# Rotating the residual instead of the weights ahead of the last feed-forward of a two-layer transformer

## The chip, the cores and the metric

The kernel runs on all 8 cores of one Trainium2 chip. The time is the device time in microseconds of the slowest core. Two cores share one of the four sequences: both compute the whole first layer for its 256 tokens, and in the second attention each computes the queries, and from there on everything, for its own 128 tokens. No core talks to another.

## What is computed

Two layers, each a pre-norm attention and a pre-norm feed-forward with residuals, width 256, 256 tokens, all in fp32:

```python
x = x + L0_attn(layernorm(x))     # 16 heads of 128, softmax, causal mask, W_O
x = x + L0_ffn(layernorm(x))      # weights rounded to fp8: silu(x @ gate * gs) * (x @ up * us) @ down * ds
x = x + L1_attn(layernorm(x))     # one head of 256, with a second softmax and a tanh bias from its first half
x = x + L1_ffn(layernorm(x))

def L1_ffn(x):                    # fwht is the normalised Walsh-Hadamard transform
    x = fwht(x * SU_ug) / 64
    x_up = x @ W_up.T * (Wscale_up * 64)
    x_gate = x @ W_gate.T * (Wscale_gate * 64)
    x = fwht(silu(x_gate) * x_up * SU_dp) / 64        # 1024 wide
    return x @ W_down.T * (Wscale_dp * 64)

def layernorm(x): return (x - mean(x)) / sqrt(var(x) + 1e-5)
```

## The kernel before

The whole program is one hand-ordered instruction stream for each engine, tied together by semaphores; nothing is scheduled automatically. An operand of the first layer's products is kept as two fp32r parts (hi, lo), and a product is three matmuls. ScalarE makes hi with a copy, VectorE or GpSimd makes lo with a subtraction.

**Stages.** (1) 16 heads in 8 pairs p = 0 to 7. For each pair TensorE projects q, k, v (`proj_tile`), makes the scores, turns the softmax (`turn`), applies it (`attend`) and adds the output projection (`project`). VectorE takes the maxima with the mask (L1054), ScalarE the exponentials (L796), GpSimd divides (L1311); for the first head of the last pair VectorE divides (L1179). In the free places VectorE rounds the fp8 weights (`fp8_next`). (2) Second norm. Its statistics and its inverse root are a chain of ten small VectorE steps (`ln_scale`, L1000 to L1022) and a last one that applies them (L1026). TensorE then turns the normed tokens (L411). (3) First feed-forward: `gate_up(c)` and `down(c-3)` for c = 0 to 5 (L585, L384). (4) Third norm, second attention. (5) Fourth norm, second feed-forward: `gate_up1(c)` and `down1(c-3)` for c = 0 to 7 (L714, L384), then the last sum (L1285) and the store.

**The Hadamard transforms.** Before the second feed-forward both are folded into its weights. For the 256-wide one TensorE multiplies the eight 512-column tiles of `ug` by the 128x128 matrix `had` (`rotate_ug`, L517) and ScalarE copies each result back over `ug` (`ug_out`, L742). Tile 0 is done in the last pair, tiles 1 to 4 while VectorE works on the second norm, tile 5 between `down(3)` and `down(4)`, tiles 6 and 7 in the third norm. The remaining factor of 2 and the signs are put into `xs`: after the turn of the fourth norm's result `normed3` (L700) ScalarE makes `xs[0]` (L742), and VectorE two sums of it with the other half (L1273). For the 1024-wide one GpSimd makes three `butterfly` passes of two instructions over `wd_a`/`wd_b` (L1322, L1323): pass 0 stands inside the loop of the pairs, ahead of the division of the very last head, and passes 1 and 2 wait for the second norm. GpSimd then multiplies `wd_b` by a row (L1385), TensorE rotates it (`rotate_wd`, L511) in the fourth norm, ScalarE copies it out (`wd_out`) and splits it (`wd_high`), and GpSimd makes the low parts `wd_lo` (L1291, written `wqkv_lo<-wd_a` in the trace).

**Other work in the gaps.** The products `wvp` and `bvp` of the value and output weights follow the last `rotate_ug`. `keep_warm(bank, n)` issues n matmuls of ones (L404) whose result nobody reads. `fp8_top(i)` (L1096) takes the maximum of one tile of the rounded weights for an overflow flag that the last sum adds; the nine of them stand in the second attention and in the fourth norm. In the third norm, TensorE builds this core's own normed tokens by eight matmuls with `own_ident`, while GpSimd picks this core's rows of the residual (L1370, L1373, L1375), scales `k_cam` (L1379) and multiplies `wd_b`.

**Order.** Each engine runs its instructions strictly in the order written, so an instruction that waits holds all behind it. All loads are issued by SyncE in the first seven pairs.

Of the kernel before, what the change touches and what calls it, by code (L numbers as in the profile page):

```python
# [24 lines left out]
P = 128  # L25
# [3 lines left out]
KC = D // P  # L29
# [8 lines left out]
WARM_LN2, WARM_LN3, WARM_LN4 = 1, 1, 2  # L38
# [8 lines left out]
UG_TILES = KC * 2 * I1 // 512  # L47
# [26 lines left out]
def build_program(nc, x_in, qkv_in, wo_in, q8_in, l1w_in, ug_in, wd_in, mats_in, vecs_in, rows_in, out):  # L74
    with ExitStack() as ctx:
# [92 lines left out]
        normed3 = sb("normed3", [P, D])  # L168
        xs = sb("xs", [P, 1 + KC, P])
        own_ident = sb("own_ident", [P, NT, P])  # L170
# [16 lines left out]
        bank_ug = [bank_s[1], bank_z, bank_t] + bank_pj + [bank_t, bank_z, bank_pj[0]]  # L187
        bank_wd = [bank_t, bank_o] + bank_pj
# [27 lines left out]
        ug_cols = ug[:, :, :, :, :].rearrange("p k c g m -> p (k c g m)")  # L216
# [68 lines left out]
        ug_ready = sem("ug_ready")  # L285
        ug_done = sem("ug_done")
# [23 lines left out]
        exp1_done = sem("exp1_done")  # L310
        norm1_done = sem("norm1_done")
# [9 lines left out]
        ln4_done = sem("ln4_done")  # L321
        ln4t_ready = sem("ln4t_ready")
# [6 lines left out]
        first_done = sem("first_done")  # L329
# [51 lines left out]
        def _(pe):  # L381
# [127 lines left out]
            def rotate_wd(n):  # L509
                pe.wait_ge(bfly, 4 + n)  # L510
# [5 lines left out]
            def rotate_ug(n):  # L516
                nc.tensor.matmul(bank_ug[n][:, :], had[:, :], ug_cols[:, n * 512:(n + 1) * 512],  # L517
                                 start=True, stop=True).then_inc(ug_ready, 1)
# [47 lines left out]
            for n in range(1, 5):  # L566
                rotate_ug(n)
            pe.wait_ge(ug_done, 1)
# [3 lines left out]
            def gate_up(c):  # L572
                if c >= 4:
                    pe.wait_ge(fused_done, c - 3)
                elif c == 0:
                    pe.wait_ge(ug_done, 5)
                elif c == 3:
                    pe.wait_ge(q8_step, 2 * Q8_STEPS)
# [37 lines left out]
            for n in range(6, UG_TILES):  # L616
                rotate_ug(n)

            pe.wait_ge(loaded_l1w, 16)
            for n in range(KC):  # L620
                mm = products(bank_pj[1][:, n * D:(n + 1) * D], [
                    (l1w[:, 4, k, n * P:(n + 1) * P], l1w[:, 3, k, :]) for k in range(KC)], start=n == 0, stop=n == 1)
            mm.then_inc(wvp_ready, 1)
            pe.wait_ge(ug_done, 6)
            pe.wait_ge(own_done, 1)
            products(bank_t[:, 0:D], [(bv_wide[:, k, :], l1w[:, 3, k, :]) for k in range(KC)])\
                .then_inc(wvp_ready, 1)
# [7 lines left out]
            pe.wait_ge(ug_done, UG_TILES)  # L635
            pe.wait_ge(wvp_done, 2)
# [8 lines left out]

            pe.wait_ge(xt_done, KC)
            k_tile(0)
            pe.wait_ge(xt_own_done, 1)
            q_tile(0)
            q_tile(1)  # L650
# [4 lines left out]
            for t in range(NT):  # L655
                mm = products(bank_z[:, t * P:(t + 1) * P], [
                    (xt[:, k, t * P:(t + 1) * P], l1w[:, 2, k, 0:P]) for k in range(KC)], start=t == 0, stop=t == 1)
            mm.then_inc(v_ready, 1)
# [36 lines left out]
            for n in range(WD_TILES - 1):  # L695
                rotate_wd(n)
            keep_warm(bank_z, WARM_LN4)
            pe.wait_ge(ln4_done, 1)
            for k in range(KC):
                mm = nc.tensor.transpose(bank_s[k][:, 0:P], normed3[:, k * P:(k + 1) * P], ident[:, :])  # L700
            mm.then_inc(ln4t_ready, 1)
            rotate_wd(WD_TILES - 1)

            def gate_up1(c):
                if c >= 4:
                    pe.wait_ge(hid1_done, c - 3)
                elif c == 2:
                    pe.wait_ge(wd_done, WD_TILES)
                bank = bank_gu1[c % 4]
                for k in range(KC):  # L710
                    if c == 0:
                        pe.wait_ge(xs_done, k + 1)
                    for g in range(2):
                        mm = nc.tensor.matmul(bank[:, g * P:(g + 1) * P], ug[:, k, c, g, :], xs[:, 1 + k, :],  # L714
# [3 lines left out]
            def down1(c):  # L718
# [4 lines left out]
                else:  # L723
                    pe.wait_ge(hid1_done, c + 1)
                    pairs = [(hid1[:, c, :], wd[:, c, :])]
# [12 lines left out]
        def _(act):  # L738
# [72 lines left out]
            def ug_out(n):  # L811
                act.wait_ge(ug_ready, n + 1)
                copy(ug_cols[:, n * 512:(n + 1) * 512], bank_ug[n][:, :]).then_inc(ug_done, 1)

# [58 lines left out]
            ug_out(0)  # L873
# [5 lines left out]

            for n in range(1, 5):  # L880
                ug_out(n)
# [15 lines left out]
            for n in range(5, UG_TILES):  # L897
                ug_out(n)
            act.wait_ge(wvp_ready, 1)
# [560 lines left out]
```

## Time and profile before

| | us |
|---|---|
| median of 3 runs | 138.59 (138.47, 138.59, 151.12) |
| the profiled execution, its own time | 137.92 |
| span of its slowest core (core 4), first to last instruction | 136.1 |
| spans of the eight cores | 133.6 to 136.1 |
| TensorE busy on core 4 | 125.6 |
| VectorE, ScalarE, GpSimd busy | 91.2, 88.9, 80.8 |

The spans are those of one execution. Times within it are counted from the span's start. The last 1.8 us of the profiled execution's own time lie outside the span.

### The profile page before, as it was taken

The page shows a single profiled execution, that of the slowest core. Times are in us where ns is not written, and L with a number is a line of the kernel's source. Part 1 is how long each engine was busy: PE and PEld are TensorE (multiplying, and loading weights), DVE is VectorE, ACT ScalarE, POOL GpSimd, SP SyncE. Part 2 cuts the span into 40 slices and gives each one's busy share as a digit, 9 for nine tenths or more (in the row PEclk, how much of TensorE's full clock was granted, in tenths as well). Part 3 has the DMA queues.
Part 4 walks back from the last instruction along what each step waited for, and adds up shares of the span by engine and source line. Part 5 has one row for each costly group of instructions (what it writes and reads, how often), then busy time and mean ns, then how long its engine had stood idle before and what let it go on. Part 6 is the DMA issues. An engine that isn't in the chain of part 4 may idle for free.

```text
span 136.1 us, 2617 instructions; the slowest of 8 cores (133.6 to 136.1 us)
## 1 busy us (share of the span) xinstructions
PE 125.6 (92%) x878; PEld 109.4 (80%) x878; DVE 91.2 (67%) x297; ACT 88.9 (65%) x242; POOL 80.8 (59%) x89
## 2 busy tenths in 40 slices
PE   5939499999999999999999989989999999899992
PEld 2429499989999999999999968739977976538990
DVE  2722565787778969789787585665749569595741
ACT  3152765899898898888967476575574433788540
POOL 0082972769898778496689983039960796007300
PEclk9999869999999999999999999999999999999999
DMA  3899999950799999950200000000000000000001
GB/s 101 171 269 323 353 284 368 335 194 8 246 284 270 323 306 342 336 217 5 77 2 2 0 0 5 0 0 0 0 5 0 0 0 0 0 0 0 7 0 39
DMA packets 4477, 16.57 MB, mean 122 GB/s; under 512 B 624, under 2 KB 1392, under 8 KB 3824
## 3 DMA queue, kind: packets, MB, share of 16 engines
q1 hardware_dynamic: 4464, 16.41, 38.4%
q8 instruction: 7, 0.11, 0.3%
q14 instruction: 6, 0.05, 0.1%
HBM read 16.28 MB, written 0.13 MB: 121 GB/s over the span
## 4 chain that ended last, share of the span: by engine, by line
PE 73%; DVE 8%; DMA 6%; ACT 4%; POOL 3%; SPq 2%; issue 2%; POOLq 0%; DVEq 0%
PE bank_pj L384 23%; PE bank_o L384 13%; DMA qkv_raw<-in_qkv 6%; PE bank_s L384 6%; PE bank_t L463 4%; PE bank_z L384 4%; PE bank_s L452 3%; PE bank_pj L585 3%; PE bank_pj L714 3%; PE bank_m L384 2%; POOL wqkv_lo L1291 2%; PE bank_z L479 2%; PE bank_z L714 2%; PE bank_m L714 1%; PE bank_pj L664 1%
## 5 line engine op out<-in xcount | busy, mean ns | idle before, releaser
L1291 POOL TENSOR_TENSOR wqkv_lo<-qkv_raw,wqkv_hi 128x512 fp32r<-128x512 f32 x24 | 30.4, 1289 | 16.7 <-ACT wqkv_hi L742 16.7
L384 PE MATMUL bank_pj<-xt_hi,wqkv_hi 128*128 128x256 f32 x64 | 19.0, 304 | 2.3 <-ACT xt_hi L742 2.3
L742 ACT ACTIVATE wqkv_hi<-qkv_raw 128x512 fp32r<-128x512 f32 x24 | 14.4, 624 | 6.6 <-DMA qkv_raw<-in_qkv 6.6
L796 ACT ACTIVATE prob<-prob,nbias 128x128 f32<-128x128 f32 (+1 forms) x32 | 14.2, 447 | 5.8 <-DVE nbias L1054 5.8
L384 PE MATMUL bank_pj<-xt_hi,wqkv_lo 128*128 128x256 f32 x64 | 17.9, 287 | 0.0
L384 PE MATMUL bank_pj<-xt_lo,wqkv_hi 128*128 128x256 f32 x64 | 17.9, 287 | 0.0
L1311 POOL TENSOR_SCALAR probn<-prob,rinv 128x128 f32<-128x128 f32 (+1 forms) x30 | 12.5, 428 | 6.8 <-DVE rinv L1062 6.6
L384 PEld LDWEIGHTS bank_pj<-xt_hi,wqkv_hi 128*128 128x128 f32 x64 | 12.4, 197 | 2.5 <-ACT wqkv_hi L742 2.5
L1054 DVE CUSTOM_DVE_ANT_0 prob<-bank_s,mask_f 128x128 f32<-128x128 f32 (+1 forms) x32 | 10.1, 356 | 6.2 <-PE bank_s L384 6.2
L384 PEld LDWEIGHTS bank_pj<-xt_lo,wqkv_hi 128*128 128x128 f32 x64 | 12.4, 196 | 0.0
L384 PEld LDWEIGHTS bank_pj<-xt_hi,wqkv_lo 128*128 128x128 f32 x64 | 12.2, 194 | 0.0
L1291 POOL TENSOR_TENSOR wo_lo<-wo_raw,wo_hi 128x512 fp32r<-128x512 f32 x8 | 10.3, 1292 | 0.0
L987 DVE TENSOR_TENSOR k_lo<-bank_pj,k_hi 128x512 fp32r<-128x512 f32 (+1 forms) x10 | 6.4, 637 | 5.1 <-ACT k_hi L742 5.0
L1291 POOL TENSOR_TENSOR wqkv_lo<-wd_a,wqkv_hi 128x512 fp32r<-128x512 f32 x3 | 3.8, 1275 | 9.2 <-ACT wqkv_hi L742 9.2
L452 PE MATMUL bank_s<-k_first,q_first 128*128 128x128 f32 x32 | 7.2, 309 | 1.7 <-DVE k_first L1037 1.7
L742 ACT ACTIVATE pt_hi<-bank_t 128x256 fp32r<-128x256 f32 x15 | 5.7, 378 | 4.0 <-PE bank_t L463 4.0
L463 PE MATMUL bank_t<-ident,probn 128*128 128x128 f32 x45 | 7.5, 275 | 0.8 <-DVE probn L1179 0.5
L384 PE MATMUL bank_o<-wo_hi,z_hi 128*128 128x256 f32 x28 | 8.1, 289 | 0.0
L987 DVE TENSOR_TENSOR pt_lo<-bank_t,pt_hi 128x256 fp32r<-128x256 f32 x15 | 6.3, 419 | 2.7 <-ACT pt_late L742 2.6
L384 PE MATMUL bank_pj<-wqkv_hi,xt_hi 128*128 128x256 f32 x28 | 8.0, 285 | 0.0
L384 PE MATMUL bank_o<-wo_hi,z_lo 128*128 128x256 f32 x28 | 7.9, 283 | 0.0
L384 PE MATMUL bank_pj<-wqkv_hi,xt_lo 128*128 128x256 f32 x28 | 7.9, 283 | 0.0
(269 smaller groups left out, 413.4 us busy)
## 6 DMA issues: line engine op xcount, KB each, us to landing
qkv_raw<-in_qkv SPq DMA_DIRECT2D x7, 768.0 KB, 13.6
q_raw<-in_q SPq DMA_DIRECT2D x2, 1152.0 KB, 12.3
wo_raw<-in_wo SPq DMA_DIRECT2D x8, 256.0 KB, 7.6
ug<-in_ug SPq DMA_DIRECT2D x1, 2048.0 KB, 12.0
l1w<-in_l1w SPq DMA_DIRECT2D x1, 1280.0 KB, 12.7
wd_a<-in_wd SPq DMA_DIRECT2D x1, 1024.0 KB, 13.7
qkv_raw<-in_qkv SPq DMA_DIRECT2D x3, 256.0 KB, 5.0
rows<-in_rows SPq DMA_DIRECT2D x1, 512.0 KB, 14.1
```

The source lines that it names most:

```text
L384: mm = nc.tensor.matmul(dst, lhs, rhs, start=start and n == 0, stop=stop and n == len(pairs) - 1)
L452: nc.tensor.matmul(bank[:, 0:P], q_first[:, slot, h, :], k_first[:, slot, h, :], start=True, stop=False)
L463: mm = nc.tensor.transpose(bank_turn(u)[:, n * P:(n + 1) * P], probn[:, u % 2, n * P:(n + 1) * P], ident[:, :])
L479: mm = nc.tensor.matmul(bank[:, z0 + P:z0 + SEQ], v_late[:, p % 2, h, :], pt_late[:, u % 2, :], start=False, stop=h == 1 or last)
L585: mm = nc.tensor.matmul(bank[:, g * SEQ:(g + 1) * SEQ], w[:, k, c, :], x[:, k, :], start=n == 0 and k == 0 and g == 0, stop=n == 1 and k = ...
L714: mm = nc.tensor.matmul(bank[:, g * P:(g + 1) * P], ug[:, k, c, g, :], xs[:, 1 + k, :], start=k == 0 and g == 0, stop=k == KC - 1 and g == 1)
L742: return nc.scalar.activation(dst, src, ACT.Copy, **kw)
L796: a = nc.scalar.activation(prob[:, u % 2, cs], prob[:, u % 2, cs], ACT.Exp, bias=nbias[:, u, qt:qt + 1], scale=-1.0, accum_out=rsum[:, u, ...
L987: return nc.vector.tensor_tensor(dst, src, f32(hi), ALU.subtract)
L1054: a = nc.vector.tensor_tensor_reduce(prob[:, u % 2, cs], bank_s[u % 2][:, cs], mask_f[:, (1 - qt) * P:2 * P], -INV_SQRT_DH, 3e38, ALU.add, ...
L1291: return nc.gpsimd.tensor_tensor(dst, src, f32(hi), ALU.subtract)
L1311: a = nc.gpsimd.tensor_scalar(probn[:, u % 2, cs], prob[:, u % 2, cs], rinv[:, u, qt:qt + 1], 1.0, ALU.mult, ALU.mult)
```

## The change

1. `rotate_ug` and its copies are gone. The residual `x3` itself is turned right after it is made and multiplied by `signed_had`, the 256x256 Hadamard matrix with the signs in its rows, from whose columns the column means were taken: so the product is the rotation of the centred residual. It needs no mean and can run beside the statistics. The inverse root then scales its two halves (VectorE one, ScalarE the other), and they are turned back into `xs`.
2. `signed_had` is made in the second norm: four signed copies on ScalarE, then the column sums on TensorE (`ones_f`) and one VectorE step that takes 1/256 of them off. `wvp` and `bvp` are made there too.
3. `butterfly` pass 0 moves behind the last head's division and the last split of GpSimd. The four `rotate_wd` move into the third norm, with their copies; GpSimd's multiplication by the row comes after them, on `wd`; `wd_high(0)` moves between the tanh and the second softmax, `wd_high(1)` behind the copy of the turned residual.
4. This core's own normed tokens are picked by GpSimd (three instructions) and turned by two transposes, in place of the eight matmuls. The value product is cut in two and moved ahead, the second query tile back. The first softmax's division goes from VectorE to ScalarE.
5. The `fp8_top` move: four into pair 6, two into the first feed-forward, three and the flag into the second.
6. `keep_warm`: 3 in place of `rotate_ug(0)` in the last pair, 4 in place of 1 in the third norm, and two single ones more in the fourth.

```diff
-WARM_LN2, WARM_LN3, WARM_LN4 = 1, 1, 2
+WARM_LN2, WARM_LN3, WARM_LN4 = 1, 4, 2
+WARM_LAST = 3
...
             turn(p, 0)
-            pe.wait_ge(loaded_had, 16)
-            pe.wait_ge(loaded_ug, 16)
             pe.wait_ge(max_done, 2 * PAIRS)
-            rotate_ug(0)
+            keep_warm(bank_s[1], WARM_LAST)
             turn(p, 1)
...
-            for n in range(1, 5):
-                rotate_ug(n)
-            pe.wait_ge(ug_done, 1)
...
+            pe.wait_ge(had_signed, 1)
+            products(bank_m[:, 0:D], [
+                (ones_f[:, :], signed_had[:, k, :, :].rearrange("p n m -> p (n m)")) for k in range(KC)])\
+                .then_inc(had_sums, 1)
             keep_warm(bank_s[1], WARM_LN2)
             turn_tokens(1)
...
-                if c == C0 + LAG - 2:
-                    rotate_ug(5)
...
             pe.wait_ge(fused_done, C0)
-            for n in range(6, UG_TILES):
-                rotate_ug(n)
...
+            pe.wait_ge(loaded_had, 16)
+            pe.wait_ge(bfly, 3)
+            for n in range(WD_TILES):
+                rotate_wd(n)
             keep_warm(bank_m, WARM_LN3)
             turn_tokens(2)
-            for k in range(KC):
-                mm = products(bank_m[:, k * P:(k + 1) * P], [
-                    (normed[:, t, k * P:(k + 1) * P], own_ident[:, t, :]) for t in range(NT)], start=k == 0, stop=k == 1)
-            mm.then_inc(xt_own_ready, 1)
...
             k_tile(0)
+            pe.wait_ge(own_normed_step, 3)
+            for k in range(KC):
+                mm = nc.tensor.transpose(bank_m[:, k * P:(k + 1) * P], own_normed[:, k * P:(k + 1) * P], ident[:, :])
+            mm.then_inc(xt_own_ready, 1)
+            v_tile(0)
             pe.wait_ge(xt_own_done, 1)
             q_tile(0)
-            q_tile(1)
+            v_tile(1).then_inc(v_ready, 1)
...
             products(bank_s[0][:, 0:SEQ], [(q1[:, 0, :], k1[:, 0, :])]).then_inc(s1_ready, 1)
+            q_tile(1)
...
-            for n in range(WD_TILES - 1):
-                rotate_wd(n)
             keep_warm(bank_z, WARM_LN4)
-            pe.wait_ge(ln4_done, 1)
+            pe.wait_ge(x3_done, 1)
             for k in range(KC):
-                mm = nc.tensor.transpose(bank_s[k][:, 0:P], normed3[:, k * P:(k + 1) * P], ident[:, :])
-            mm.then_inc(ln4t_ready, 1)
-            rotate_wd(WD_TILES - 1)
+                mm = nc.tensor.transpose(bank_t[:, k * P:(k + 1) * P], x3[:, k * P:(k + 1) * P], ident[:, :])
+            mm.then_inc(x3t_ready, 1)
+            keep_warm(bank_z, 1)
+            pe.wait_ge(x3t_done, 1)
+            pe.wait_ge(had_centred, 1)
+            for n in range(KC):
+                products(bank_rot[n][:, 0:P], [(x3t[:, k, :], signed_had[:, k, n, :]) for k in range(KC)])\
+                    .then_inc(rotated_ready, 1)
+            keep_warm(bank_z, 1)
+            for k in range(KC):
+                pe.wait_ge((ln4_done, ln4_second)[k], 1)
+                mm = nc.tensor.transpose(bank_s[k][:, 0:P], rotated3[:, k * P:(k + 1) * P], ident[:, :])
+                mm.then_inc(ln4t_ready, 1)
...
             softmax1(0, bank_s[0])
+            act.wait_ge(rinv1_done, 1)
+            copy(probn1[:, :], prob1[:, 0, :], scale=rinv[:, UNITS, 0:1]).then_inc(norm1_done, 1)
             turned1(0)
...
+            wd_high(0)
             softmax1(1, bank_o)
             turned1(1)
             load_table(ACT.Silu)
+            act.wait_ge(x3t_ready, 1)
+            copy(x3t[:, :, :], two(bank_t[:, 0:D])).then_inc(x3t_done, 1)
+            wd_high(1)
+            act.wait_ge(rstd_done, 4)
+            act.wait_ge(rotated_ready, KC)
+            copy(rotated3[:, P:2 * P], bank_rot[1][:, 0:P], scale=nwt[:, 1, 0:1]).then_inc(ln4_second, 1)
+            act.wait_ge(ln4t_ready, 2)
+            copy(xs[:, 1, :], bank_s[1][:, 0:P]).then_inc(xs_done, 1)
...
             ln_scale(1, lambda t: x3[:, :])
-            ln_apply(normed3[:, :], x3[:, :], 0).then_inc(ln4_done, 1)
-            fp8_top(7)
-            fp8_top(8)
...
+            v.wait_ge(rotated_ready, 1)
+            nc.vector.tensor_scalar(rotated3[:, 0:P], bank_rot[0][:, 0:P], nwt[:, 1, 0:1], None, ALU.mult)\
+                .then_inc(ln4_done, 1)
+            v.wait_ge(ln4t_ready, 1)
+            nc.vector.tensor_copy(xs[:, 0, :], bank_s[0][:, 0:P]).then_inc(xs_first, 1)
...
...
-                    butterfly(0, wd_b, wd_a)
+            butterfly(0, wd_b, wd_a)
             pool.wait_ge(ln_done, 2 * NT)
...
-            pool.wait_ge(ln_done, 2 * NT + 1)
+            pool.wait_ge(ln_done, 3 * NT)
+            for t in range(NT):
+                nc.gpsimd.tensor_scalar(own[:, t, :], normed[:, t, :], vec(V_SEL + t), 1.0, ALU.mult, ALU.mult)\
+                    .then_inc(own_normed_step, 1)
+            pool.wait_ge(own_normed_step, 2)
+            nc.gpsimd.tensor_tensor(own_normed[:, :], own[:, 0, :], own[:, 1, :], ALU.add).then_inc(own_normed_step, 1)
...
-            pool.wait_ge(bfly, 3)
             for n in range(WD_TILES):
+                pool.wait_ge(wd_done, n + 1)
                 cs = slice(2 * n, 2 * n + 2)
-                nc.gpsimd.tensor_tensor(wd_b[:, cs, :], wd_b[:, cs, :],
-                                        down_row.unsqueeze(1).broadcast_to([P, 2, D]), ALU.mult).then_inc(bfly, 1)
+                nc.gpsimd.tensor_tensor(wd[:, cs, :], wd[:, cs, :],
+                                        down_row.unsqueeze(1).broadcast_to([P, 2, D]), ALU.mult).then_inc(wd_scaled, 1)
```

## Rows read from the trace of the kernel before

**Rows 1.** Busy us of PE, PEld, DVE, ACT, POOL by stage, clock, DMA share, GB/s.
```profile
20.00:80.00 60.00, 59.68 (x497) 58.44 (x495) 46.98 (x151) 48.82 (x144) 47.19 (x57) 1.00 0.58 190
```
**Rows 2.** Timeline of the last pair: start, us, engine, line, out<-in, [idle before].
```profile
77.77 2.42 POOL L1323 TENSOR_TENSOR wd_b<-wd_a 128x1024 f32<-128x1024 f32 x1
...
79.47 1.06 DVE L1179 TENSOR_SCALAR probn<-prob,rinv 128x128 f32<-128x128 f32 x2
...
80.58 0.55 PE L463 MATMUL bank_t<-ident,probn 128*128 128x128 f32 x3 [0.45 <-DVE probn L1179]
```
**Rows 3.** VectorE's groups by form: count | busy us, mean ns.
```profile
L1179 DVE TENSOR_SCALAR probn<-prob,rinv 128x128 f32<-128x128 f32 x1 | 0.8, 795 | 0.0
...
L1179 DVE TENSOR_SCALAR probn<-prob,rinv 128x256 f32<-128x256 f32 x1 | 0.3, 340 | 0.0
```
**Rows 4.** The chain that ended last, first feed-forward to second attention: start, us, what.
```profile
99.54 0.86 PE bank_t L517 x2
...
106.04 0.22 PE bank_m L404
106.25 0.44 PE bank_s L411 x4
106.69 0.89 PE bank_m L384 x8
```
**Rows 5.** Timeline, first feed-forward's end and third norm.
```profile
99.53 0.41 DVE L987 TENSOR_TENSOR wqkv_lo<-bank_s,wqkv_hi 128x256 fp32r<-128x256 f32 x1
...
105.30 0.73 DVE L1026 TENSOR_SCALAR normed<-xres,mv,nwt 128x256 f32<-128x256 f32 x2
...
105.81 1.03 POOL L1370 TENSOR_SCALAR qkv_raw<-xres,vecs 128x256 f32<-128x256 f32 x2 [5.00 <-DVE normed L1026]
...
106.92 0.73 POOL L1373 TENSOR_TENSOR qkv_raw<-qkv_raw 128x256 f32<-128x256 f32 x1
...
107.62 0.38 ACT L742 ACTIVATE qkv_raw<-bank_m 128x256 f32<-128x256 f32 x1 [0.62 <-PE bank_m L384]
...
109.35 0.70 PE L384 MATMUL bank_s<-qkv_raw 128*128 128x256 f32 x2
```
**Rows 6.** Timeline, first softmax of the second attention.
```profile
111.53 0.63 DVE L1243 TENSOR_SCALAR probn<-prob,rinv 128x256 f32<-128x256 f32 x1
```
**Rows 7.** Timeline, fourth norm.
```profile
118.58 0.48 DVE L1262 SCALAR_TENSOR_TENSOR x<-bank_m,rinv,qkv_raw 128x256 f32<-128x256 f32 x1 [0.58 <-PE bank_m L384]
...
120.74 0.16 DVE L1020 SCALAR_TENSOR_TENSOR nwt<-nwt 128x1 f32<-128x1 f32 x1
...
120.94 0.16 DVE L1022 SCALAR_TENSOR_TENSOR nwt<-nwt 128x1 f32<-128x1 f32 x1
...
121.46 1.27 DVE L1096 TENSOR_REDUCE q_top<-q 128x1 f32<-128x512 f32 x2
121.59 0.20 PEld L700 LDWEIGHTS bank_s<-ident,normed 128*128 128x128 f32 x2 [0.62 <-DVE normed L1026]
...
122.07 0.37 ACT L742 ACTIVATE xs<-bank_s,vecs 128x128 f32<-128x128 f32 x1 [0.15 <-PE bank_s L700]
122.34 0.62 ACT L742 ACTIVATE wqkv_hi<-wd_a 128x512 fp32r<-128x512 f32 x1
...
123.03 2.61 POOL L1291 TENSOR_TENSOR wqkv_lo<-wd_a,wqkv_hi 128x512 fp32r<-128x512 f32 x2 [8.52 <-ACT wqkv_hi L742]
123.04 0.97 PEld L714 LDWEIGHTS bank_z<-xs,ug 128*128 128x128 f32 x8 [0.97 <-DVE xs L1273]
```
**Rows 8.** Timeline of the start: GpSimd and VectorE on core 4.
```profile
7.17 3.74 POOL L1291 TENSOR_TENSOR wqkv_lo<-qkv_raw,wqkv_hi 128x512 fp32r<-128x512 f32 x3 [6.73 <-ACT wqkv_hi L742]
...
10.11 0.82 DVE L1119 SCALAR_TENSOR_TENSOR cam<-vecs 128x1 f32<-128x1 f32 x1
```
**Rows 9.** Busy time around a wait of TensorE, columns as in rows 1.
```profile
14.11:15.84 1.73, 0.00 (x0) 0.00 (x0) 1.43 (x4) 1.73 (x6) 1.73 (x2) 1.00 1.04 367
16.00:19.30 3.30, 3.30 (x17) 3.30 (x18) 1.59 (x10) 1.46 (x7) 2.56 (x4) 0.50 0.99 305
```

More of the change, by code:

```diff
@@ L644, in q_tile, with v_tile @@
                     (l1w[:, 0, k, n * P:(n + 1) * P], xt_own[:, k, :]) for k in range(KC)]).then_inc(q_ready, 1)
+            def v_tile(t):
+                return products(bank_z[:, t * P:(t + 1) * P], [
+                    (xt[:, k, t * P:(t + 1) * P], l1w[:, 2, k, 0:P]) for k in range(KC)], start=t == 0, stop=t == 1)
             pe.wait_ge(xt_done, KC)
             k_tile(0)
+            pe.wait_ge(own_normed_step, 3)
[3 more added lines that the diff above has]
+            v_tile(0)
             pe.wait_ge(xt_own_done, 1)
             q_tile(0)
-            q_tile(1)
+            v_tile(1).then_inc(v_ready, 1)
             pe.wait_ge(q_done, 1)
@@ L877, in _ @@
             load_table(ACT.Silu)
-            for n in range(1, 5):
-                ug_out(n)
+            act.wait_ge(loaded_had, 16)
+            for k, n, sign in ((0, 0, vec(V_SU)), (0, 1, vec(V_SU)), (1, 0, vec(V_SU + 1)), (1, 1, su_neg[:, :])):
+                a = copy(signed_had[:, k, n, :], had[:, :], scale=sign)
+            a.then_inc(had_signed, 1)
+            act.wait_ge(wvp_ready, 1)
+            copy(wvp[:, :, :], two(bank_t[:, :])).then_inc(wvp_done, 1)
+            act.wait_ge(wvp_ready, 2)
+            copy(bvp[:, :], bank_z[:, 0:D]).then_inc(wvp_done, 1)
             ln_hi(1)
@@ L896, in _, with wd_out, wd_high @@
             load_table(ACT.Exp)
-            for n in range(5, UG_TILES):
-                ug_out(n)
-            act.wait_ge(wvp_ready, 1)
-            copy(wvp[:, :, :], two(bank_pj[1][:, :])).then_inc(wvp_done, 1)
-            act.wait_ge(wvp_ready, 2)
-            copy(bvp[:, :], bank_t[:, 0:D]).then_inc(wvp_done, 1)
+            def wd_out(n):
+                act.wait_ge(wd_ready, n + 1)
+                for c in range(2):
+                    at = 2 * n + c
+                    a = copy(wd[:, at, :], bank_wd[n][:, c * D:(c + 1) * D], scale=vec(V_SUDP + at))
+                a.then_inc(wd_done, 1)
+            def wd_high(n):
+                act.wait_ge(wd_scaled, n + 1)
+                copy(wd_hi[:, 2 * n:2 * n + 2, :], wd[:, 2 * n:2 * n + 2, :]).then_inc(wd_hi_done, 1)
+            for n in range(WD_TILES):
+                wd_out(n)
             act.wait_ge(lnt_ready, 2 * KC + 1)
@@ L1162, in _ @@
                         fp8_next()
+                    else:
+                        fp8_top(0)
+                        fp8_top(1)
                     sums(p, 1)
@@ L1170, in _ @@
                         fp8_next()
+                    else:
+                        fp8_top(2)
+                        fp8_top(3)
             p = PAIRS - 1
@@ L1211, in _ @@
                     hidden_lo(c - 1)
+                if c in (0, 2):
+                    fp8_top(4 + c // 2)
             v.wait_ge(loaded_rows, 16)
@@ L1247, in _ @@
                                     row(R_VB)[:, 0:P].unsqueeze(1).broadcast_to([P, NT, P]), ALU.add).then_inc(v_done, 1)
-            for i in range(2, 6):
-                fp8_top(i)
             softmax1(1, bank_o)
```

137 lines of the change are left out of this document (62 added, 75 removed).

## The prediction

> **What bounds the kernel now.** I read the busy time by stage first, then the chain that ended last, then the timelines around each norm. In the pairs TensorE is busy 59.68 of 60 us at the full clock [rows 1]: nothing is to be gained there but on TensorE, and the change adds no work to it there. So the time can only move where the chain leaves TensorE (the last pair's softmax, the three norms, the second attention) or where TensorE does work that its neighbours don't need. Every saving below is counted from one such place to the next, against the profiled execution: 136.1 us of span and 1.8 around it, 137.92, which is 0.67 under the median of 138.59. I carry the difference over to the median.
>
> **Last pair.** The reader is to see a 128x128 division of VectorE that takes 795 ns, while the one twice as wide takes 340 [rows 3]. It starts at 79.47, and GpSimd's second butterfly instruction ends at 77.77 + 2.42 = 80.19 [rows 2]: VectorE is held until then. The change moves the butterfly behind this. The first division then takes at most 0.34, so the pair ends at about 80.05 instead of 80.53. TensorE would start the turn at 80.13 instead of 80.58 (its work before runs until the wait of 0.45 in the same row begins): 0.45 saved. Three warming matmuls (3 x 0.22 [rows 4]) replace 0.86 of `rotate_ug(0)`, but the next products wait for ScalarE and VectorE behind the first turn, which only move by the 0.45. Bounds: 0.2 (if the last head's division on GpSimd, moved by only 0.3, is late) to 0.6. I take **-0.45**. The butterfly (2 x 2.4) now runs on GpSimd after its last split, where it waited for the second norm anyway; it is done about a microsecond before VectorE's small steps of that norm.
>
> **Pair 6 and second norm.** Four `fp8_top` of 0.64 (two take 1.27 [rows 7]) go where VectorE did four roundings of the same width in the pairs before; the last two end just as the next scores come. 0, at worst +0.1. In the second norm four `rotate_ug` of 0.86 make way for `wvp` (four products of 256 columns, 0.43 each), `bvp` (two) and the sums (two): 8 x 0.43 = 4 x 0.86 = 3.44. An even exchange beside the same VectorE chain: 0. The signed copies start on ScalarE behind its table load, and are done before TensorE comes to the sums. VectorE's subtraction of the means fills its wait for the first silu; only `gate_up(3)` waits for it. Without that cover it would cost its length, some 0.65.
>
> **First feed-forward.** `rotate_ug(5)`, 0.86, stands on the chain from 99.54 [rows 4]. Without it `down(4)` waits for VectorE's low part, ready at 99.53 + 0.41 = 99.94 [rows 5], and starts at about 100.05 instead of 100.40: **-0.35**. The two `fp8_top` in this loop delay the middle tiles by up to 0.75, but VectorE has caught up by tile 4, before that part is needed: 0, at worst +0.2.
>
> **Third norm.** The chain is TensorE's own: it turns the tokens at 106.25 to 106.69 [rows 4], though the second `normed` is ready at 105.30 + 0.73 = 106.03 [rows 5]. Afterwards four `rotate_wd` and four warming matmuls (3.44 + 0.87) start 0.35 earlier, from 101.38, and end at 105.69, as the second `normed` does (105.68). The turn then ends 0.56 earlier. But what comes next is longer. The 0.89 of eight matmuls [rows 4] goes, and GpSimd's three instructions come: they wait for both `normed`, start at 105.8, take 1.03 and 0.73 with a handover of 0.08 [rows 5], and end at 107.64. Two transposes and their handover, 0.48 as at 121.59 to 122.07 [rows 7], ScalarE's copy, 0.38 [rows 5], then `q_tile(0)` with its handover (0.5) and ScalarE's 0.37: the first scores start at 109.5 instead of 109.35 [rows 5]. `k_tile(0)` and `v_tile(0)` fit into these waits. So this stage gives all of the 0.35 back and 0.17 more: **+0.52** from the feed-forward's end. Bounds: +0.1 (were GpSimd's steps hidden) to +0.9.
>
> **Second attention.** The division of the first softmax, 0.63 on VectorE [rows 6], in part again a wait for GpSimd, becomes a copy of ScalarE, 0.38 to 0.47, with one more handover; the value product no longer stands ahead of the turn on TensorE. **-0.25** (0 to -0.4). `wd_high(0)` fits into ScalarE's wait for the second maximum.
>
> So `x3` starts 0.45 + 0.35 + 0.25 - 0.52 = 0.53 earlier.
>
> **Fourth norm.** Count from the start of `x3`, t. Before, the feed-forward began at 123.04 - 118.58 = t + 4.46 [rows 7], the inverse root was ready at t + 2.52 (121.10), and two `fp8_top` stood ahead of `xs`. After: transposes from t + 0.53, copy of `x3` turned on ScalarE from t + 1.01 to 1.40, four products (4 x 0.22) until about t + 2.45, in time for the root. From the root on: scaling (0.35), transpose with handover (0.37), copy (0.3), handovers (0.1): 1.12. This gives t + 3.65, a saving of 0.81.
>
> But `wd_high(1)` stands on ScalarE right behind the copy: it starts at t + 1.29, takes 0.62, and 0.07 later GpSimd starts its low part [rows 7]: t + 1.99, for 1.28 (3.74 for three in [rows 8]), until t + 3.27. VectorE's last two steps start at 120.74 and 120.94, t + 2.16 and t + 2.36 [rows 7], and both read two tensors of SBUF. What such a step does beside such a subtraction is seen at the start: the 128x1 step of the same kind takes 0.82 instead of 0.16, and ends at 10.93, where GpSimd's third subtraction ends (7.17 + 3.74 = 10.91) [rows 8]. So the first of the two ends at t + 3.29, the other at t + 3.49, and the root is 0.97 late. The feed-forward begins at t + 4.6: **+0.15** against before, instead of -0.81.
>
> The page "SBUF — State Buffer" of the Trainium skill (section "Who interferes with whom") says that a VectorE instruction with two SBUF inputs and a GpSimd one that reads SBUF exclude each other for a whole instruction, and that the order of issue decides who waits. By this rule the margin is between t + 1.99 and t + 2.16; were VectorE first for both steps, GpSimd would wait and the sum would be that of the first rival. Rows 8 show only VectorE waiting.
>
> **Second feed-forward.** TensorE runs it through without a gap, so it starts later or earlier as a whole. The three `fp8_top` and the flag go where VectorE waits for silu; the flag (three steps of 0.16) ends before the last product. GpSimd's third low part falls where it fell. 0, at worst +0.3.
>
> **Sum.** -0.45 - 0.35 + 0.52 - 0.25 + 0.15 = -0.38: 137.54 for the profiled execution, **138.2** beside the median. A measurement of this kernel can tell some 2% from no change, 2.8 us; this is no change.
>
> **Rivals.**
> (a) The root is not held: GpSimd's subtraction comes after the two steps or they slip in ahead. For it: only 0.17 us of margin, made of six handovers. Against it: a tie goes to the earlier one, and the margin would have to grow by 0.37 the other way for both steps to be free. Then -0.53 - 0.81 = -1.34: 137.25.
> (b) TensorE's clock falls in the fourth norm, and the kernel is slower. Before, three rotations of 0.86 fill that gap; now TensorE is idle some 1.3 us while the root is held. For it: after a wait of 1.73 us that ended at 15.84, the granted clock of core 4 was 0.50 for 3.3 us [rows 9], the level of 1.2 GHz. Against it: warming matmuls stand around each wait, and the waits are shorter. It decides once the slowest core starts the second feed-forward at that level: 3.3 us at half speed are 1.65 lost, on my sum 139.9. The page "TensorE: Matmul & The Clock Gate" (section "PE-mode transpose") adds that transposes don't count as busy for the clock in the way matmuls do; four of the new instructions in this gap are transposes, and no row here separates them.
> (c) The change does not do what it says in the last pair: were VectorE's slow division due to something else than the butterfly, 0.45 would stay: 138.65.
> (d) The wait for GpSimd in the third norm is hidden (its steps faster than in the rows, or TensorE later than I count), and the root is not held either: -1.9, 136.7.
>
> **How the numbers follow.** Forecast 0.50; (a) 0.27; (b) 0.09; (c) 0.06; (d) 0.08. Faster by over 2% means under 135.8: a part of (d) and of what I overlook, 0.05. Slower by over 2% means over 141.4: two such clock losses or a serialisation that I missed, 0.03. Within 2%: 0.92. The range must take in (a) and most of the spread of the executions shown (137.92 to 138.59), and leave out (b) and part of (d): 136.7 to 139.0.
>
> **What would show it.** The last pair: the two divisions together under 0.6. First feed-forward: no gap over 0.1 more than the low part explains. Third norm: the first scores 3.8 after the second `normed`, with TensorE waiting for the transposes of this core's tokens. Fourth norm: the step L1020 of before, in its new place, lasting over 0.9 and ending with GpSimd's `wd_lo`, and the first product of the second feed-forward 4.6 after `x3`; at 3.65 I am wrong and (a) is right. The forecast as a whole is wrong if the time is under 137 or over 139.

## The result, and the profile after

The changed kernel is slower by 1.0%: the ratio to the kernel before is 1.010, with a 95% interval of 1.0068 to 1.0131. That is inside the 2% that the forecast called no change, but the interval leaves 1 out. Its median is 139.75 us of ten executions (138.89 to 151.24). The kernel before, run beside it, has 138.2 to 138.93 in five executions and 149.8 to 151.1 in five that were disturbed by the chip, as one of the ten of the changed kernel was, so that the medians are not compared. The forecast was 138.2 with a range up to 139.0. The result lies outside the range, on the other side of no change.

The profiled execution took 139.84 us with a span of 138.1 on core 4, against 137.92 and 136.1. Each stage was measured on each core from a VectorE or TensorE instruction that both kernels have. The cores agree within 0.03 us in every row but the last, so they can be read from any of them (core 4 here):

| Stage, us | before | after | difference | forecast |
|---|---|---|---|---|
| last pair, first maximum to `xres` | 9.18 | 8.67 | -0.51 | -0.45 |
| second norm, `xres` to first `normed` | 3.20 | 3.19 | 0 | 0 |
| first feed-forward, to `scaled` | 11.47 | 11.34 | -0.13 | -0.35 |
| third norm, `scaled` to first `rmax` | 8.68 | 9.43 | +0.75 | +0.52 |
| second attention, `rmax` to `x3` | 8.49 | 8.45 | -0.04 | -0.25 |
| fourth norm, `x3` to first product | 4.46 | 4.71 | +0.25 | +0.15 |
| second feed-forward, to the last sum | 10.45 | 11.33 to 11.55 on cores 0 to 5, 10.49 on cores 6 and 7 | +1.04 on average of the six | 0 |

The sum is 1.36 us on a core that has the last term, or 1.0%. The profiled core 4 stands 2.0 behind because it also reached the last pair 0.56 later: its granted clock (the share of its full clock that TensorE is given) was 0.77 between 5 and 20 us, where it had been 0.89 before. It varies there from execution to execution: in the experiments below that share these first 20 us, the same core has 0.89 or 1.00. So the 0.56 is not counted as an effect of the change.

The largest term is the one that the forecast put at nothing. The busy time by stage shows it, with the columns of [rows 1]. First core 4, whose second feed-forward begins at 123.93, in stretches of 6 us and of 0.2:

```profile
118.00:124.00 6.00, 3.99 (x20) 2.37 (x21) 3.83 (x13) 2.94 (x6) 1.26 (x1) 1.00 0.00 0
124.00:130.00 6.00, 6.00 (x52) 6.00 (x53) 3.96 (x11) 3.04 (x10) 1.28 (x1) 0.95 0.02 4
130.00:136.00 6.00, 5.34 (x37) 4.79 (x35) 3.00 (x11) 1.50 (x5) 0.00 (x0) 0.81 0.00 0
128.20:128.40 0.20, 0.20 (x5) 0.20 (x4) 0.20 (x1) 0.14 (x1) 0.20 (x1) 1.00 0.00 0
128.40:128.60 0.20, 0.20 (x4) 0.20 (x3) 0.20 (x2) 0.00 (x0) 0.03 (x1) 0.87 0.00 0
128.60:128.80 0.20, 0.20 (x4) 0.20 (x3) 0.20 (x2) 0.00 (x0) 0.00 (x0) 0.81 0.00 0
```

The clock is full while TensorE waits in the norm, and for 4.5 us of full work after it. At 128.5 it begins to fall, is at 0.81 within 0.2 us, and stays there until TensorE's work ends. TensorE is busy throughout, so nothing it did just then explains it. Core 6, on the same program and with the same 4.71 in the norm, keeps the full clock:

```profile
124.00:130.00 6.00, 6.00 (x56) 6.00 (x55) 4.60 (x14) 3.48 (x12) 1.29 (x1) 1.00 0.00 0
130.00:136.00 6.00, 3.10 (x24) 2.59 (x22) 2.37 (x9) 0.93 (x3) 0.00 (x0) 1.00 0.06 22
```

The chain of work that ended last on core 4 gives the price. The same group of eight products takes 0.89 at the full clock and 1.07 after the fall:

```profile
121.38 1.12 DVE nwt L1031
123.93 1.13 PE bank_z L726 x8
125.06 0.89 PE bank_m L726 x8
...
129.49 1.07 PE bank_m L726 x8
130.96 1.07 PE bank_pj L726 x8
```

The first line of it is the other thing to see: a step on a single column of VectorE lies on the path for over a microsecond. The timeline of the fourth norm, to be laid beside [rows 7], shows why (start, us, engine, line, and in brackets the idle time before it):

```profile
119.22 0.48 DVE L1285 SCALAR_TENSOR_TENSOR x<-bank_m,rinv,qkv_raw 128x256 f32<-128x256 f32 x1 [1.33 <-PE bank_m L397]
...
120.52 0.62 ACT L755 ACTIVATE wqkv_hi<-wd_a 128x512 fp32r<-128x512 f32 x1
...
121.22 1.26 POOL L1316 TENSOR_TENSOR wqkv_lo<-wd_a,wqkv_hi 128x512 fp32r<-128x512 f32 x1 [4.16 <-ACT wqkv_hi L755]
...
121.38 1.11 DVE L1031 SCALAR_TENSOR_TENSOR nwt<-nwt 128x1 f32<-128x1 f32 x1
...
122.53 0.16 DVE L1033 SCALAR_TENSOR_TENSOR nwt<-nwt 128x1 f32<-128x1 f32 x1
...
123.12 0.20 PEld L714 LDWEIGHTS bank_s<-ident,rotated 128*128 128x128 f32 x2 [1.47 <-DVE rotated L1292]
```

GpSimd's subtraction starts 0.16 ahead of the step L1031 and ends at 122.48; the step ends at 122.49. It took 0.16 before [rows 7]. As the forecast had it, this is the wait that takes the place of the one removed. The last line shows what follows: TensorE's weight load (PEld) stands idle for 1.47 behind it. The forecast had seen an idle time there, in its rival (b), but gave it no cost in the sum.

In the third norm GpSimd's steps stand where they were expected, and the transposes (L653) and the query product behind them (at 108.86) come only after them:

```profile
106.06 0.94 POOL L1392 TENSOR_SCALAR qkv_raw<-normed,vecs 128x256 f32<-128x256 f32 x2 [5.19 <-DVE normed L1039]
...
107.07 1.10 PE L397 MATMUL bank_pj<-qkv_raw,l1w 128*128 128x256 f32 x4 [0.61 <-DVE qkv_raw L1256]
107.08 0.72 POOL L1395 TENSOR_TENSOR own_normed<-qkv_raw 128x256 f32<-128x256 f32 x1
...
108.00 0.38 PE L653 MATMUL bank_m<-ident,own_normed 128*128 128x128 f32 x2
...
108.42 0.38 ACT L755 ACTIVATE qkv_raw<-bank_m 128x256 f32<-128x256 f32 x1 [1.65 <-PE bank_m L653]
...
108.86 0.71 PE L397 MATMUL bank_pj<-qkv_raw,l1w 128*128 128x128 f32 x4
...
109.61 0.37 ACT L933 ACTIVATE qkv_raw<-bank_pj,vecs 128x128 f32<-128x128 f32 x1 [0.80 <-PE bank_pj L397]
...
110.77 0.42 DVE L1264 TENSOR_REDUCE rmax<-bank_s 128x1 f32<-128x256 f32 x1 [2.08 <-PE bank_s L397]
```

### The profile page after: what moved, and what is told of

The parts are those of the page before. It is cut to its first block, busy times and chain, and to the rows that moved or that the text cites. A ratio compares the mean times of both kernels' runs of the same rounds, so it can differ in the third digit from the quotient of the medians.

```text
span 138.1 us, 2619 instructions; the slowest of 8 cores (135.8 to 138.1 us)
## 1 busy us (share of the span) xinstructions
PE 125.5 (91%) x874; PEld 110.3 (80%) x878; DVE 90.6 (66%) x297; ACT 86.9 (63%) x241; POOL 81.7 (59%) x90
## 4 chain that ended last, share of the span: by engine, by line
PE 76%; DVE 7%; DMA 5%; ACT 4%; issue 3%; POOL 2%; SPq 2%; DVEq 0%; POOLq 0%
PE bank_pj L397 26%; PE bank_o L397 13%; PE bank_z L397 5%; PE bank_s L397 5%; DMA qkv_raw<-in_qkv 5%; PE bank_t L476 4%; PE bank_s L465 3%; PE bank_pj L600 3%; PE bank_pj L726 3%; PE bank_z L492 2%; POOL wqkv_lo L1316 2%; PE bank_z L726 2%; PE bank_m L726 1%; PE bank_pj L523 1%; DVE nwt L1031 1%
## 5 line engine op out<-in xcount | busy, mean ns | idle before, releaser
L397 PE MATMUL bank_pj<-xt_hi,wqkv_hi 128*128 128x256 f32 x64 | 19.6, 316 | 2.2 <-ACT xt_hi L755 2.2
L397 PE MATMUL bank_pj<-xt_hi,wqkv_lo 128*128 128x256 f32 x64 | 18.6, 300 | 0.0
L397 PE MATMUL bank_pj<-xt_lo,wqkv_hi 128*128 128x256 f32 x64 | 18.5, 299 | 0.0
L397 PEld LDWEIGHTS bank_pj<-xt_hi,wqkv_hi 128*128 128x128 f32 x64 | 12.9, 208 | 2.4 <-ACT wqkv_hi L755 2.4
L397 PEld LDWEIGHTS bank_pj<-xt_lo,wqkv_hi 128*128 128x128 f32 x64 | 13.0, 208 | 0.0
L397 PEld LDWEIGHTS bank_pj<-xt_hi,wqkv_lo 128*128 128x128 f32 x64 | 12.9, 208 | 0.0
L397 PE MATMUL bank_o<-wo_lo,z_hi 128*128 128x256 f32 x28 | 7.9, 283 | 0.0
L397 PE MATMUL bank_pj<-wqkv_lo,xt_hi 128*128 128x256 f32 x28 | 7.9, 282 | 0.0
```

The lines of the kernel that those rows point to most:

```text
L397: mm = nc.tensor.matmul(dst, lhs, rhs, start=start and n == 0, stop=stop and n == len(pairs) - 1)
```

## The experiments

Ten kernels were run, each in alternation with the kernel before on the same chip: 1 to 4 on one chip, 5 to 8 on a second, 9 and 10 on a third. Ratios are to the kernel before. The changed kernel itself was not run again beside them. Each is compared with it by these ratios and by the stages of the profiles, one profiled execution for each kernel.

**1. `wd_high(1)` behind the copy of `xs[1]`, in the changed kernel.** This takes away what holds the root.

```
             copy(x3t[:, :, :], two(bank_t[:, 0:D])).then_inc(x3t_done, 1)
-            wd_high(1)
...
             copy(xs[:, 1, :], bank_s[1][:, 0:P]).then_inc(xs_done, 1)
+            wd_high(1)
```

> The changed kernel with ScalarE's wd_high(1) moved from behind the copy of the turned residual to behind the copy of xs[1]. Theory A (GpSimd's low part holds VectorE's step L1031 for 1.1 us, and the idle TensorE then loses clock: 0.81 from about 4.6 us after the second feed-forward's start): L1031 takes 0.16, the second feed-forward starts 3.75 us after x3 instead of 4.7, the clock stays at 1.00 more often; 1.0 to 2.0 us faster than the changed kernel, so 0.993 to 1.000 of the kernel before. Rival B (the clock falls in the second feed-forward whatever the wait before it): 0.95 us faster only, and the 0.81 stays on most cores; 1.003 of the kernel before. Rival C (the step is long for another reason): nothing changes, 1.010.

Measured: 0.9974 (0.9931 to 1.0016), median 137.60. This is below the changed kernel's 1.0068 to 1.0131, and cannot be told from the kernel before. The fourth norm takes 3.76, the second feed-forward 10.48, and the clock in it is 1.00 on all eight cores. The timeline of its fourth norm:

```profile
120.08 0.16 DVE L1031 SCALAR_TENSOR_TENSOR nwt<-nwt 128x1 f32<-128x1 f32 x1
120.27 0.16 DVE L1033 SCALAR_TENSOR_TENSOR nwt<-nwt 128x1 f32<-128x1 f32 x1
...
121.68 1.13 PE L726 MATMUL bank_z<-xs,ug 128*128 128x128 f32 x8 [0.30 <-DVE xs L1296]
...
122.29 1.26 POOL L1316 TENSOR_TENSOR wqkv_lo<-wd_a,wqkv_hi 128x512 fp32r<-128x512 f32 x1 [6.58 <-ACT wqkv_hi L755]
```

The step is at 0.16 again. In these profiles one displaced instruction of 0.62 makes both differences: 0.95 in the norm directly, and about 1.0 in the next stage by the clock. TensorE's idle time in the norm shrank with it. Whether that is what keeps the clock, the next experiment asks.

**2. Six warming matmuls instead of one ahead of the second turn, the root still held.** This separates the clock from the hold.

```
-            keep_warm(bank_z, 1)
+            keep_warm(bank_z, 6)
             for k in range(KC):
...
```

> The changed kernel with six warming matmuls instead of one between the rotation and the second turn of the fourth norm (1.1 us more of TensorE work, in the time in which it waits for the held root). Theory A (idle time of TensorE in the fourth norm brings the clock of 0.81): L1031 still takes 1.1 us, the second feed-forward starts 4.7 us after x3 as before, but its length falls from 11.4 to about 10.4 us; 1.003 of the kernel before. Rival B (the clock falls for another reason, the raw weights or the order of work in that stage): no change, 1.010 of the kernel before.

Measured: 1.0057 (1.0020 to 1.0094), median 138.50. This interval overlaps that of the changed kernel, so the time alone does not show a gain; the stages do. The step is still held for 1.12, the norm still takes 4.71, and yet the second feed-forward takes 10.49 at clock 1.00 on all eight cores. The step, the norm and the second feed-forward on core 4:

```profile
119.78 1.12 DVE L1031 SCALAR_TENSOR_TENSOR nwt<-nwt 128x1 f32<-128x1 f32 x1
...
117.62:122.33 4.71, 3.83 (x21) 1.97 (x20) 3.83 (x13) 1.74 (x5) 1.27 (x1) 1.00 0.00 0
...
122.34:132.82 10.48, 10.37 (x86) 9.88 (x86) 6.48 (x20) 4.54 (x15) 1.29 (x1) 1.00 0.01 2
```

The warmings do nothing but keep TensorE at work while it waits. So the fall goes with TensorE's idle time in the norm, and the hold matters only by making it. By this run alone it could also be the chip that keeps the clock; experiments 9 and 10 compare two kernels on one chip.

**3. Both: `wd_high(1)` late, and two warmings at each of the two places.**

```
-            keep_warm(bank_z, 1)
+            keep_warm(bank_z, 2)
...
-            keep_warm(bank_z, 1)
+            keep_warm(bank_z, 2)
...
-            wd_high(1)
...
+            wd_high(1)
```

> The changed kernel with wd_high(1) moved behind the copy of xs[1], and two warming matmuls instead of one in each of the two waits around the rotation. Theory A: both losses go, the second feed-forward starts 3.75 us after x3 and takes 10.4 us: 2.0 us faster than the changed kernel, 0.995 of the kernel before. Rival B (the clock falls anyway): as the run without the extra warming, 1.003.

Measured: 0.9974 (0.9937 to 1.0011), median 137.67, with the stages of the first. With the root free, more warming buys nothing.

**4. The butterfly alone, in the kernel before**, moved behind the last split.

```
-                    butterfly(0, wd_b, wd_a)
+            butterfly(0, wd_b, wd_a)
```

> The kernel before with one edit: GpSimd's first butterfly pass stands behind its last split instead of ahead of the last head's division. Theory A (the pass held VectorE's division in the last pair): the two divisions take 0.55 instead of 1.06 and all that follows comes 0.45 us earlier, 0.997 of the kernel before. Rival C (the division is slow for another reason, or the gain is lost in the second norm): 1.000.

Measured: 0.997 (0.9938 to 1.0002). The last pair takes 8.67 instead of 9.18, and all other stages are as before. The two divisions of [rows 2], 1.06 there, in the timeline of this run:

```profile
78.74 0.55 DVE L1179 TENSOR_SCALAR probn<-prob,rinv 128x128 f32<-128x128 f32 x2
```

This one edit gives the whole gain of the last pair, and rival (c) is out. The ratio alone, whose interval touches 1, would not show it.

**5. This core's tokens by TensorE alone.** To the kernel of the first experiment: eight products of `normed` with a diagonal selection matrix (`own_ident`, made on GpSimd at the start) take the place of GpSimd's three steps and the two transposes; `v_tile(0)` goes behind `q_tile(0)`, and `v_tile(1)` behind the scores.

```
+            for k in range(KC):
+                mm = products(bank_m[:, k * P:(k + 1) * P], [
+                    (normed[:, t, k * P:(k + 1) * P], own_ident[:, t, :]) for t in range(NT)], ...)
+            mm.then_inc(xt_own_ready, 1)
```

> The run with the late wd_high(1), and this core's own normed tokens built as before: eight matmuls with own_ident ahead of k_tile(0), no GpSimd step for them; v_tile(0) then stands between q_tile(0) and the scores, v_tile(1) behind the scores. Theory A (the three GpSimd steps are what the third norm lost): from the last down product to the first maximum 8.6 instead of 9.44 us, and all else as without this edit; 0.8 us faster than that run, 0.991 of the kernel before. Rival (TensorE's own matmuls and the rotations moved into this norm cost as much): 9.3 or more, 0.997.

Measured: 0.9876 (0.9824 to 0.9928), median 136.48. The third norm takes 8.53 instead of 9.43: so 0.9 of it was the wait for GpSimd and the turn behind it. The second attention takes 8.91 instead of 8.45, a new wait. In its timeline the exponential follows only when ScalarE is through with `q_part(1)` (the line L933), which waits for TensorE, and there `v_tile(1)` now stands ahead:

```profile
109.35 0.16 DVE L1265 TENSOR_SCALAR nbias<-rmax 128x1 f32<-128x1 f32 x1
...
109.78 0.37 ACT L933 ACTIVATE qkv_raw<-bank_t,vecs 128x128 f32<-128x128 f32 x1 [1.68 <-PE bank_t L397]
110.05 0.47 ACT L942 ACTIVATE prob<-bank_s,nbias 128x256 f32<-128x256 f32 x1
```

The exponential could start at 109.5 and starts at 110.05.

**6. `q_part(1)` behind the first exponential**, in the kernel of the first experiment, to see how much of the missing 0.2 in the second attention is this hold.

```
-            for n in range(KC):
-                q_part(n)
+            q_part(0)
...
             softmax1(0, bank_s[0])
+            q_part(1)
```

> The run with the late wd_high(1), and ScalarE's q_part(1) behind the first exponential of the second attention instead of ahead of it. Theory A (the second query tile, now late, holds the exponential; with the division on ScalarE this eats the 0.25 us forecast for this stage): from the first maximum to x3 8.3 instead of 8.46 us. Rival (the copy with the scale and its handover are alone as long as VectorE's held division was): 8.45.

Measured: 0.9945 (0.9910 to 0.9979), and 8.40 for the stage against 8.45: 0.05 gained. In this run the exponential starts at once, but the copy that divides takes 0.51 on ScalarE, and `q_part(1)` now stands between the two:

```profile
110.45 0.15 DVE L1265 TENSOR_SCALAR nbias<-rmax 128x1 f32<-128x1 f32 x1
...
110.64 0.47 ACT L941 ACTIVATE prob<-bank_s,nbias 128x256 f32<-128x256 f32 x1 [1.44 <-DVE nbias L1265]
...
111.11 0.36 ACT L933 ACTIVATE qkv_raw<-bank_t,vecs 128x128 f32<-128x128 f32 x1
...
111.44 0.51 ACT L755 ACTIVATE probn<-prob,rinv 128x256 f32<-128x256 f32 x1
```

So the hold explains at most a tenth of a microsecond. The rest is that 0.51 and a handover to ScalarE are nearly as long as VectorE's held 0.63 [rows 6].

**7. Experiments 3, 5 and 6 together.**

> All three edits and the extra warming in the fourth norm together: late wd_high(1), own tokens by matmuls, exponential ahead of q_part(1). By the sum of the stages (last pair -0.5, first feed-forward -0.13, third norm -0.1, second attention -0.15, fourth norm -0.7, second feed-forward 0) 1.6 us faster than the kernel before, 0.989. If the gains overlap or a new wait takes their place: 0.993 to 0.997.

Measured: 0.9829 (0.9753 to 0.9905), with 135.29 as the lowest time; it rests on three executions, hence the wide interval. The stages add up to 1.56 less than before, a ratio of 0.989, which the interval holds. They are those of the parts: 8.52 for the third norm and 8.40 for the attention (the new wait of the fifth is gone with `q_part(1)` out of the way), 3.75 and 10.49. This is faster than both kernels.

**8. The kernel before with less work in its fourth norm.** Each of its four rotations of `wd` is replaced by four bf16 matmuls of 128 columns on ones. The last feed-forward so multiplies by something else than its weights. Its instructions are the same, but other numbers pass through them, and no run here separates that from the idle time.

```
-                nc.tensor.matmul(bank_wd[n][:, :], had[:, :],
-                                 wd_b[:, :, :].rearrange("p c m -> p (c m)")[:, n * 512:(n + 1) * 512],
+                for h in range(4):
+                    mm = nc.tensor.matmul(bank_wd[n][:, h * P:(h + 1) * P], ones_b[:, 0:P], ones_b[:, 0:P],
```

> The kernel before with its four rotations of wd replaced by four bf16 matmuls of ones of 128 columns each, whose result stands in for the rotated weights (so the last feed-forward computes something else): TensorE has 0.22 us of work in place of each 0.86. No other part of the change is in it. Theory A (idle TensorE in the fourth norm is enough for the clock of 0.81 later): 0.81 on most cores in the second feed-forward, which takes 11.4 us there. Rival B (it needs something else of the change, its raw weights or the load of the other engines): 10.45 on all cores. The fourth norm itself keeps its 4.46 us or loses up to 0.3.

Measured: 1.0103 (1.0059 to 1.0147). The fourth norm still takes 4.46, with nothing of VectorE held, and the second feed-forward 11.09 to 13.35 on the eight cores, against 10.45. So the clock falls without any other edit of the change. TensorE's idle time in the norm is about 2.8 here, more than the 1.96 of the changed kernel, and what comes is mostly the form that rival (b) had named: seven of the eight cores fall to the lower level (0.5 of the full clock, 1.2 GHz) around the end of the norm and recover later, six of them with nothing else. Core 4 is one:

```profile
122.00:124.00 2.00, 2.00 (x12) 2.00 (x11) 0.10 (x1) 0.99 (x3) 1.97 (x2) 0.50 0.03 8
124.00:126.00 2.00, 2.00 (x11) 2.00 (x11) 0.67 (x3) 0.72 (x3) 0.00 (x0) 0.50 0.01 4
```

Only cores 0 and 1 show the late 0.81, core 1 with nothing before it, and core 0 behind the early fall:

```profile
120.00:122.00 2.00, 1.33 (x7) 1.00 (x8) 1.97 (x7) 1.17 (x4) 0.21 (x1) 0.60 0.00 0
122.00:124.00 2.00, 2.00 (x11) 2.00 (x11) 0.28 (x2) 1.18 (x4) 2.00 (x2) 0.55 0.03 8
124.00:126.00 2.00, 2.00 (x20) 2.00 (x19) 0.90 (x3) 1.39 (x5) 0.38 (x2) 1.00 0.02 4
...
128.00:130.00 2.00, 2.00 (x19) 2.00 (x18) 1.09 (x4) 0.94 (x4) 0.00 (x0) 0.90 0.00 0
130.00:132.00 2.00, 2.00 (x17) 2.00 (x17) 0.55 (x3) 0.57 (x3) 0.00 (x0) 0.81 0.00 0
```

**9. Three warmings instead of one in the changed kernel**, between the change and the second experiment.

```
-            keep_warm(bank_z, 1)
+            keep_warm(bank_z, 3)
```

> The changed kernel with three warming matmuls instead of one between the rotation and the second turn (six were enough to keep the clock at 1.00 on all cores). Theory A (idle time of TensorE in the fourth norm brings the 0.81, by its amount): fewer cores than the six of eight show 0.81 in the second feed-forward, the others take 10.49 us there; 1.005 to 1.010 of the kernel before. Rival (any warming at this place is enough, or only all of it): no core, or six of eight.

Measured: 1.0047 (1.0014 to 1.0079). Six cores take 10.49 at the full clock, and cores 4 and 5 take 11.2, falling late in the same form (0.82 and 0.83 from 128 to 134 us). With one, three and six warmings the profiled executions have six, two and no cores that fall, and TensorE is idle for 1.96, 1.53 and 0.88 of the 4.71. The hold and the length of the norm are the same in all three, but they were not run beside each other.

**10. The seventh without the added warmings.**

```
-            keep_warm(bank_z, 2)
+            keep_warm(bank_z, 1)
...
-            keep_warm(bank_z, 2)
+            keep_warm(bank_z, 1)
```

> The best combination (late wd_high(1), own tokens by matmuls, exponential ahead of q_part(1)) without the extra warming in the fourth norm. If the warming is needed only while the root is held: the same stages as with it, 10.49 us in the second feed-forward on all cores, 0.985 of the kernel before. If it is needed here too: 0.81 on some cores, 0.992.

Measured: 0.9889 (0.9842 to 0.9936), median 136.65, with 3.76 and 10.48 in the last two stages and the clock at 1.00 in the second feed-forward. The intervals of this and of the seventh overlap widely, and no stage differs, so the warmings of the seventh are not what it gains by. This kernel (idle for 0.94 in the norm, no core falls) and the ninth (1.53, two cores fall) ran on the same chip, as did the eighth (2.8, all fall) and the fifth to seventh (0.94 and less, none). So the chip does not explain which kernels fall.

## Why the prediction was wrong

**The step that failed is "Second feed-forward: 0, at worst +0.3".** It lost 1.04 on six of the eight cores. The step put the clock at nothing: TensorE does run it through without a gap, as the step says, but not at the same clock. Rival (b) had named this and was given 0.09. Its direction was right, its form was not. It looked for 0.50 directly behind the wait, because [rows 9] had that, and priced it at 1.65. What came was 0.81 after 4.5 us of full work on core 4, until the end, at 1.04. The argument against it, "the waits are shorter", compared single waits. What had changed was the work between them. The windows from `x3` to the first product on core 4, before and after:

```profile
118.58:123.04 4.46, 4.19 (x12) 1.43 (x11) 4.14 (x16) 3.69 (x11) 0.01 (x1) 1.00 0.00 0
```
```profile
119.22:123.93 4.71, 2.75 (x15) 1.49 (x15) 3.83 (x13) 1.73 (x5) 1.26 (x1) 1.00 0.00 0
```

TensorE's idle time went from 0.27 to 1.96. In the first experiment it is 0.94 (2.82 busy of 3.76), and no core falls. The four rotations that left this norm (three ahead of the turn, one behind it) had been taken for work without which it only gets shorter. Experiment 8 shortens just them and loses the clock, experiment 2 puts work of no use in their place, and no core falls. All these edits change the idle time of all eight cores together, so they do not show whether a core's own idle time decides. That this is no accident of one execution shows in the mean clock of each core over its whole span, where 0.975 is mostly a core that falls twice, once in the first 20 us and once at the end. In the nine executions of the changed kernel under 140 us three to five cores stand at 0.976 or less, in thirty of the kernel before (beside the first experiment) at most one.

**The hold in the fourth norm was right.** Forecast: the step ends with GpSimd's subtraction and lasts over 0.9, the first product at `x3` + 4.6. Measured 1.11 and 4.71; the 0.1 too much lies behind the root, where scaling, turn and copy took 1.24 (122.69 to 123.93) instead of 1.12. Experiment 1 shows the other side, 3.76 where the working without a hold gave 3.65. The page "SBUF — State Buffer" of the Trainium skill (section "Who interferes with whom") has two such instructions exclude each other in the order of issue, and the trace agrees: with GpSimd 0.16 ahead it is VectorE that waits, to within 0.01 of GpSimd's end. Rivals (a) and (d) needed the root free and fall with it.

**The last pair was right:** -0.51 against -0.45, and by the named cause alone.

**The first feed-forward was mis-sized:** -0.13 against -0.35. Counted from `xres`, which starts at 86.79 after and at 86.74 before, `down(4)` starts 0.40 earlier, a little more than forecast, but it costs more at its start. The chain after, and the same two products of the chain before:

```profile
99.66 0.34 DVE wqkv_lo L998
...
100.05 0.51 PE bank_o L397 x2
```
```profile
100.40 0.23 PE bank_o L384 x2
```

TensorE comes from a wait there and no longer from work. Of the 0.40 saved, 0.28 was paid for starting, and about 0.12 is left.

**The third norm was mis-sized:** +0.75 against +0.52. GpSimd's chain was in fact quicker than forecast: it ends 1.84 behind the second `normed` (105.96 to 107.80), where 1.96 was counted. From there to the first scores it was 2.23 (to 110.03) against 1.86: the two transposes with their handover took 0.62 instead of 0.48, and `q_tile(0)` with its handover 0.81 instead of 0.5. The transposes begin only at 108.00, when TensorE is nearly through with `k_tile(0)` (the line at 107.07). The four products of `q_tile(0)` take 0.71 from the first start to the last end, where half of a running group of eight is 0.45, which is about what the forecast took. Experiment 5 shows the size of the whole detour, 0.90.

**The second attention was mis-sized:** -0.04 against -0.25. The copy was taken at 0.38 to 0.47 and took 0.51, and `q_part(1)` holds the exponential for 0.1, which the forecast had not looked at. Experiment 6 takes that hold away and gains 0.05.

The four smaller misses have one sign. Together they are 0.22 + 0.23 + 0.21 + 0.10, less 0.06 in the last pair, or 0.70, and with the clock's 1.04 they make up the 1.74 between the forecast of -0.38 and the 1.36 of the table. Without the clock the stages give +0.32. The forecast's range would have held that, but only by its width: the four misses alone turn the small gain into a small loss. The second experiment, which is nearly this case, has 0.3 to 1.3 (0.2% to 0.94%).

## What to carry to other kernels

Work that fills a gap of TensorE is not free to remove: ask of every stage behind a gap at which clock it will run, count TensorE's work in the gap before and after, and try warming matmuls there when it drops. Look at the clock of all cores, and until the end of the stage. A small step with two SBUF inputs on the path should have no long GpSimd subtraction issued just ahead of it; moving the one ScalarE copy that releases GpSimd went with a ratio of 0.997 instead of 1.010. And where an edit turns back-to-back products into a wait, charge the restart (here 0.28 for the first two products) against the gain.

## What the runs showed of the hardware

The granted clock took a value between its two levels of 1.2 and 2.4 GHz: 0.81, steady for the 6.9 us of continuous work that were left on core 4, beside the 0.50 of [rows 9]. It came 4.5 us after the first product of the stage on core 4 (4.2 to 5.5 over the six cores), and with no wait beside it. Products of 128 columns went from 0.89 to 1.07 for eight, a factor of 1.20, or 0.83 in clock.

The cores that show 0.81 come in whole pairs of neighbouring numbers in each profile: 0 to 5 of the changed kernel, 4 and 5 in experiment 9, 0 and 1 in experiment 8. The early 0.50 of experiment 8 is not so: it comes on all cores but core 1. The two cores of a pair compute the same sequence. So the 0.81 need not be decided by each core's own TensorE, and it may be of another kind than the 0.50. No run here shows what the two cores share in it. The page "TensorE: Matmul & The Clock Gate" of the Trainium skill (section "PE-mode transpose") says that transposes do not count as work for the clock as matmuls do; four of the instructions in this gap are transposes, and no run here exchanged them for matmuls, so whether they had a part in it is open. Open too is what sets the delay and the level of 0.81, and why the same program with the same waits lets some pairs fall and others not.
